# Attention with one combined query-key weight, scaled input as keys, and value products over 128 rows

**Profiler page.** One profiled execution on the slowest core, in us unless ns is written; L12 is line 12 of the kernel. 1 busy time (PEld: TensorE's weight loads), 2 busy tenths in 40 slices (PEclk: granted clock), 3 DMA queues, 4 the chain that ended last, 5 costly groups with the idle time before them and its releaser, 6 DMA issues. The chain is left out here.

```text
span 3307.4 us, 153264 instructions
## 1 busy us (share of the span) xinstructions
PE 2983.3 (90%) x64309; PEld 2539.7 (77%) x64309; DVE 1901.8 (58%) x10240; ACT 2053.7 (62%) x6842; POOL 827.7 (25%) x1449
## 2 busy tenths in 40 slices
PE   0799999999999999999999996999999997777685
PEld 0799999999999999999999995666666665555331
DVE  6455555555555555555555554667667676666114
ACT  3577777777777777777777773555555554544100
POOL 0223232323232323223232322322222221121000
PEclk9999999999999999999999997999999998888658
DMA  5000000000000000000000000111111111121578
GB/s 228 3 5 5 5 5 5 5 5 5 5 4 5 5 5 5 5 5 4 5 5 5 4 5 24 65 52 40 51 52 52 52 39 65 78 90 64 193 244 317
DMA packets 73236, 149.72 MB, mean 45 GB/s; under 512 B 25504, under 2 KB 31072, under 8 KB 72416
## 3 DMA queue, kind: packets, MB, share of 16 engines
q1 hardware_dynamic: 59920, 120.43, 10.1%
q10 hardware_dynamic: 10320, 11.09, 1.1%
q0 software_dynamic: 2304, 8.39, 0.6%
HBM read 96.22 MB, written 26.48 MB: 37 GB/s over the span
## 5 line engine op out<-in xcount | busy, mean ns | idle before, releaser
L574 DVE CUSTOM_DVE_ANT_1 h_parts<-ps_ta,h_parts 128x64 f16<-128x64 f32 x1024 | 230.1, 225 | 646.4 <-ACT ps_ta L494 635.7
L414 PE MATMUL ps_ha<-h_parts,w_hi 128*128 128x32 f16 x8192 | 519.5, 177 | 0.1
L492 ACT ACTIVATE h_parts<-ps_ha,z_undo 128x64 f16<-128x64 f32 x1024 | 319.3, 312 | 317.0 <-PE ps_ha L414 280.8
L414 PE MATMUL ps_ha<-h_parts,w_lo 128*128 128x32 f16 x8192 | 514.8, 176 | 0.0
L414 PE MATMUL ps_hb<-h_parts,w_lo 128*128 128x32 f16 x8192 | 514.7, 176 | 0.0
L414 PE MATMUL ps_hb<-h_parts,w_hi 128*128 128x32 f16 x8192 | 514.5, 176 | 0.0
L414 PEld LDWEIGHTS ps_ha<-h_parts,w_hi 128*128 128x128 f16 x8192 | 395.0, 96 | 62.4 <-issue 52.3
L414 PE MATMUL ps_ha<-h_parts,w_hi_s 128*128 128x32 f16 x8192 | 369.5, 176 | 0.6 <-DVE none L574 0.6
L414 PE MATMUL ps_hb<-h_parts,w_hi_s 128*128 128x32 f16 x8192 | 359.6, 176 | 0.0
L414 PEld LDWEIGHTS ps_hb<-h_parts,w_hi 128*128 128x128 f16 x8192 | 349.7, 96 | 0.0
L414 PEld LDWEIGHTS ps_ha<-h_parts,w_lo 128*128 128x128 f16 x8192 | 349.7, 96 | 0.0
(11 more groups left out here) (265 smaller groups left out, 8333.2 us busy)
## 6 DMA issues: line engine op xcount, KB each, us to landing
w<-in_w SPq DMA_DIRECT2D x32, 1024.0 KB
x_sb<-in_x SPq DMA_DIRECT2D x8, 2048.0 KB, 22.8
r_b<-s_ln SPq DMA_DIRECT2D x32, 512.0 KB, 3.5
mr_b<-s_ln SPq DMA_DIRECT2D x32, 512.0 KB, 4.8
xs<-x_sb SPq DMA_DIRECT2D x32, 512.0 KB, 3.0
out_y<-x_sb SPq DMA_DIRECT2D x32, 512.0 KB, 6.5
s_wn<-wn POOLq DMA_DIRECT2D x16, 512.0 KB, 3.6
wn_c<-s_wn ACTq DMA_DIRECT2D x16, 512.0 KB, 5.8
```

What stands on the lines that cost most here:

```text
L414: ins = nc.tensor.matmul(ps_h[half][i][:, p, m % 2, s // 2, :], w[:, k, m * 128:(m + 1) * 128], hx[q][:, k, r, :], start=False, stop=last, ...
L492: nc.scalar.activation(h_hi[p][:, 2 * half:2 * half + 2, s, :], z, ACT.Tanh, scale=z_undo[:, 0:1]).then_inc(hi_ready[half], 1)
L574: nc.vector.tensor_tensor_reduce(h_lo[p][:, 2 * half:2 * half + 2, s, :], h[half][:], h_hi[p][:, 2 * half:2 * half + 2, s, :], H_SCALE, -3 ...
```

**Timings so far.**

| what | before |
|---|---|
| median of 3 runs | 3311.03 us (3310.95 to 3313.47) |
| profiled execution | 3309.28 us, its span 3307.4 us |
| attention, first to last `nm` instruction (L1129) | 2075.4 to 2756.8 us, 256 tiles |
| busy in 100 us of attention (2200 to 2300) | PE 94.47, PEld 67.32, DVE 70.20, ACT 52.18, POOL 28.44 |
| the same, 2500 to 2600 | PE 94.59, PEld 68.23, DVE 69.83, ACT 52.03, POOL 27.03 |
| granted TensorE clock in both | 1.00 |

**Computes.**

```python
x = x + _L0_conv_ref(_gn(x), ...)
t = _to_tokens(x)
t = t + _L1_attn_ref(_ln_t(t), ...)      # _ln_t: (v - mean) / sqrt(var + eps) over the 128 channels
t = t + _L1_ffn_ref(_ln_t(t), ...)

def _L1_attn_ref(x, Wq, bq, Wk, bk, Wv, bv, Wo, bo, Ws, bs):
    mask = _sparse_mask(S, _spike_indicators(x, Ws, bs))   # window of 128, every 64th key, first 4 keys
    Q = x @ Wq + bq
    K = x @ Wk + bk
    V = x @ Wv + bv
    scores = jnp.einsum('bid,bjd->bij', Q, K) * scale
    scores = jnp.where(mask[None, :, :], scores, -jnp.inf)
    w = jax.nn.softmax(scores, axis=-1)
    out = jnp.einsum('bij,bjd->bid', w, V)
    return out @ Wo + bo
```

**Patch.** Keys are no longer projected. Wq Wk^T is formed once (`wa`), so that a query times the scaled input gives the score; what the key bias adds to a query's whole row falls out of the softmax, and the mean of a token is taken care of by weights whose rows have their mean subtracted. Each key tile holds the scaled input, laid out as 19 global and 128 own keys per block, so that a tile's 275 keys lie next to each other. The value weights get one more column (129), which gives the row term used for the exponential's bias. The 19 rows of probabilities for the global keys are transposed as part of a 128-wide block, and the global values are padded with zero rows to 128.

```diff
@@ build_mask: Wq, Wk, Wv loaded, each row's mean subtracted, products formed once
+                ch.step(v.tensor_reduce(w_mean[:], w_t[:], AX_X, ALU.add))
+                ch.step(v.tensor_scalar(w_mean[:], w_mean[:], 1.0 / C, None, ALU.mult))
+                for k in range(3):
+                    ch.step(v.tensor_scalar(w_t[:, k, :], w_t[:, k, :], w_mean[:, k:k + 1], None, ALU.subtract))
...
@@ pe_proj: seven pieces become five
-                if kind in "qk":
-                    last = nc.tensor.matmul(bank[:], (wq if kind == "q" else wk)[:], ln[:, h * 512:(h + 1) * 512])
-                elif kind == "v":
...
+                if piece < 2:
+                    last = nc.tensor.matmul(bank[:], wa[:], lk[p][:, 4 * piece:4 * piece + 4, NG:])
                 else:
-                    pe.wait_ge(lng_ready, b + 1)
-                    pe.wait_ge(v_evac, 3 * b + 1)
-                    last = nc.tensor.matmul(bank[0:NG, 0:C], ln_g[:], wvo[:])
+                    blocks = range(3 * (piece - 2), min(3 * (piece - 1), NQ))
+                    for n, j in enumerate(blocks):
+                        last = nc.tensor.matmul(bank[:, n * V:(n + 1) * V], lk[p][:, j, NG:], wvx[:],
+                                                start=(n == 0), stop=True, skip_group_check=True)
...
@@ pe_transpose, pe_values, act_pt
-                nc.tensor.transpose(out[:, 1, :], w[:, Q:2 * Q], ident[:])
-                nc.tensor.transpose(out[0:NG, 2, :], w[:, 2 * Q:NK], ident[:]).then_inc(t_done, 1)
+                nc.tensor.transpose(out[:, 1, :], w[:, OWN:NK], ident[:])
+                nc.tensor.transpose(out[:, 2, :], w[:, Q:2 * Q], ident[:]).then_inc(t_done, 1)
...
-                nc.tensor.matmul(out, vg[p][:], w[0:NG, 2, :], start=False, stop=True, skip_group_check=True
+                nc.tensor.matmul(out, vg[p][:], w[:, 2, :], start=False, stop=True, skip_group_check=True
                                  ).then_inc(pv_done, 1)
...
-                nc.scalar.copy(pt[i % 2][:, lo:2, :], ps_t[i % 2][:, lo:2, :])
-                nc.scalar.copy(pt[i % 2][0:NG, 2, :], ps_t[i % 2][0:NG, 2, :]).then_inc(pt_ready, 1)
+                nc.scalar.copy(pt[i % 2][:, lo:3, :], ps_t[i % 2][:, lo:3, :]).then_inc(pt_ready, 1)
...
@@ dve_before (copies of the keys of the block before) is gone; dve_mask
-                nc.vector.tensor_scalar(nm[:, c:c + 1], mx[:, c:c + 1], -SCALE, None, ALU.mult).then_inc(nm_ready, 1)
+                nc.vector.tensor_scalar(nr[:, c:c + 1], mx[:, c:c + 1], row, -SCALE, ALU.add, ALU.mult
+                                        ).then_inc(nr_ready, 1)
+                dve.wait_ge(nr_ready, n + 1)
+                nc.vector.scalar_tensor_tensor(nm[:, c:c + 1], row, SCALE, nr[:, c:c + 1], ALU.mult, ALU.add
+                                               ).then_inc(nm_ready, 1)
...
@@ GpSimd: scale and centre become one product, straight into the key tile
+                    if b >= 2:
+                        pool.wait_ge(s_done, NQ * (b - 1))
+                    nc.gpsimd.tensor_tensor(k[:, :, NG:], xb(b).rearrange("c (i q) -> c i q", q=Q),
+                                            r_b[p][:].rearrange("c (i q) -> c i q", q=Q), ALU.mult
+                                            ).then_inc(x_scaled, 1)
```

More of the change, by code:

```diff
@@ L818, in pipelined, with build_mask @@
         one(i, i // 2, i % 2)
-def build_mask(nc, d, spikes, ln_r, ln_mr, mask, wvo, bvo):
+def build_mask(nc, d, spikes, ln_r, mask, wa, bqk, wvx, bvx):
     with ExitStack() as ctx:
@@ L828, in build_mask @@
         tri = st.sb("tri", [Q, 2 * Q])
-        wv_t = st.sb("wv_t", [C, C])
+        w_t = st.sb("w_t", [C, 3, C])
+        w_mean = st.sb("w_mean", [C, 3])
         wo = st.sb("wo", [C, C])
-        bv = st.sb("bv", [C, 1])
+        bq, bk, bv = st.sb("bq", [C, 1]), st.sb("bk", [C, 1]), st.sb("bv", [C, 1])
         bv_cols = st.sb("bv_cols", [C, C])
+        bq_cols = st.sb("bq_cols", [C, C])
         ps_n = st.ps("ps_n", [Q, 2, 512])
@@ L836, in build_mask @@
         ready = st.sem("mask_inputs_ready")
+        centred = st.sem("weights_centred")
         counted = st.sem("counted")
+        products = st.sem("products_done")
         step = st.sem("mask_step")
         saved = st.sem("ln_saved")
+        LOADS = 8
         with nc.Block() as block:
@@ L844, in _ @@
                 sp.dma_start(d["s_ln"][0], ln_r[:]).then_inc(saved, 16)
-                sp.dma_start(d["s_ln"][1], ln_mr[:]).then_inc(saved, 16)
-                sp.wait_ge(saved, 32)
+                sp.wait_ge(saved, 16)
             @block.scalar
             def _(act):
-                for dst, name in ((tri, "c_tri"), (wv_t, "L1_attn_Wv"), (wo, "L1_attn_Wo"), (bv, "L1_attn_bv")):
-                    act.dma_start(dst[:], d[name]).then_inc(loaded, 16)
+                for dst, name in ((w_t[:, 0, :], "L1_attn_Wq"), (w_t[:, 1, :], "L1_attn_Wk"),
+                                  (w_t[:, 2, :], "L1_attn_Wv"), (wo[:], "L1_attn_Wo"), (bq[:], "L1_attn_bq"),
+                                  (bk[:], "L1_attn_bk"), (bv[:], "L1_attn_bv"), (tri[:], "c_tri")):
+                    act.dma_start(dst, d[name]).then_inc(loaded, 16)
             @block.tensor
@@ L859, in _ @@
                 last.then_inc(counted, 1)
[L860 to L863, removed]
+                pe.wait_ge(centred, 1)
+                nc.tensor.matmul(ps_w[:, 0, 0:C], w_t[:, 0, :], w_t[:, 1, :], start=True, stop=True,
+                                 skip_group_check=True)
+                nc.tensor.matmul(ps_w[:, 0, C:2 * C], w_t[:, 2, :], wo[:], start=False, stop=True,
+                                 skip_group_check=True)
+                nc.tensor.matmul(ps_w[:, 0, 2 * C:2 * C + 1], w_t[:, 0, :], bk[:], start=False, stop=True,
+                                 skip_group_check=True)
+                nc.tensor.matmul(ps_w[:, 0, 2 * C + 1:2 * C + 2], w_t[:, 1, :], bq[:], start=False, stop=True,
+                                 skip_group_check=True)
+                nc.tensor.matmul(ps_w[:, 1, 0:C], bv_cols[:], wo[:], start=True, stop=True, skip_group_check=True)
+                nc.tensor.matmul(ps_w[:, 1, C:C + 1], bq_cols[:], bk[:], start=False, stop=True,
+                                 skip_group_check=True).then_inc(products, 1)
             @block.vector
@@ L878, in _, with attention @@
                 ch.step(v.memset(local_bias[:, 0:FIRST], NEG))
+                own = Q + NG
                 for i in range(NQ):
[L880 to L884, removed]
-                                  key_bias[:].rearrange("p (a b) -> p a b", b=STRIDE)[:, 1:, 0])
[L886 to L891, removed]
+                    if i:
+                        v.tensor_tensor(mask[:, i, 0:Q], tri[:, 0:Q], local_bias[:, (i - 1) * Q:i * Q], ALU.add)
+                    v.tensor_tensor(mask[:, i, own:], tri[:, Q:], local_bias[:, i * Q:(i + 1) * Q], ALU.add)
+                    v.tensor_copy(mask[:, i, Q:Q + FIRST], key_bias[:, 0:FIRST])
+                    v.tensor_copy(mask[:, i, Q + FIRST:own],
+                                  key_bias[:].rearrange("p (a b) -> p a b", b=STRIDE)[:, 1:, 0])
+                dve.wait_ge(products, 1)
+                v.tensor_copy(wa[:], ps_w[:, 0, 0:C])
+                v.tensor_copy(wvx[:], ps_w[:, 0, C:2 * C + 1])
+                v.tensor_copy(bqk[:], ps_w[:, 0, 2 * C + 1:2 * C + 2])
+                v.tensor_copy(bvx[:], ps_w[:, 1, 0:C + 1])
+def attention(nc, d, x_sb, mask, wa, bqk, wvx, bvx):
     NK = 2 * Q + NG
+    OWN = Q + NG
+    V = C + 1
     LAG_T, LAG_V = 2, 3
@@ L900, in attention @@
         st = Store(nc, ctx)
-        wq, wk = st.sb("wq", [C, C]), st.sb("wk", [C, C])
-        bq, bk, bo = st.sb("bq", [C, 1]), st.sb("bk", [C, 1]), st.sb("bo", [C, 1])
+        bo = st.sb("bo", [C, 1])
         ident = st.sb("ident", [128, 128])
[L904 to L907, removed]
+        r_b = [st.sb(f"r_b{p}", [C, L]) for p in range(2)]
+        lk = [st.sb(f"lk{p}", [C, NQ, OWN]) for p in range(2)]
         qt = [st.sb(f"qt{p}", [C, L]) for p in range(2)]
-        kt = [st.sb(f"kt{p}", [C, NQ, NK]) for p in range(2)]
-        vt = [st.sb(f"vt{p}", [Q, NQ, C]) for p in range(2)]
-        vg = [st.sb(f"vg{p}", [NG, C]) for p in range(2)]
+        vt = [st.sb(f"vt{p}", [Q, NQ, V]) for p in range(2)]
+        vg = [st.sb(f"vg{p}", [Q, C]) for p in range(2)]
         pr = [st.sb(f"pr{i}", [Q, NK]) for i in range(4)]
         pt = [st.sb(f"pt{i}", [Q, 3, Q]) for i in range(2)]
-        mx, nm, den, rden, rv = (st.sb(n, [Q, 2 * NQ]) for n in ("mx", "nm", "den", "rden", "rv"))
+        mx, nr, nm, den, rden, rv = (st.sb(n, [Q, 2 * NQ]) for n in ("mx", "nr", "nm", "den", "rden", "rv"))
         ps_p = [st.ps(f"ps_p{i}", [128, 512]) for i in range(2)]
@@ L921, in attention @@
         waits_apart = st.sem("attn_waits_apart")
[L922 to L925, removed]
+        bc_loaded = [st.sem(f"ln_factors_loaded{p}") for p in range(2)]
+        x_scaled = st.sem("x_scaled")
```

(177 more changed lines are left out.)

64 lines of the change are left out of this document (16 added, 48 removed).

**Estimate beforehand.** TensorE was taken to bound attention; with less TensorE work, VectorE's loop and a stall, a sample falls from 21.3 to about 18.4 us, times 32 is 93 us less: 3218 us, 8 in 10 between 3176 and 3240 us.

**Outcome.** Change in run time: -2.4%.

The changed kernel takes 3231.4 us (median of four runs, 3227.51 to 3236.77) against 3312.25 us of the kernel before on the same chip: a ratio of 0.9757, interval 0.9745 to 0.9768, so 81 us less. The profiled execution has a span of 3231.0 us against 3307.4 us, 76.4 us less.

The account below looks back on a forecast made before the run.

Parts of the forecast that it names:

- The value product and the one ahead of it: Attention, every tile: 19-row product plus its predecessor become 128-row products of about 0.23 us each, saving 2.2 us a sample.
- TensorE's work falls to 16.1 us: Attention, per sample: without key projection (1.9 us) and 19-row products (2.2 us), TensorE's own work is about 16.1 us.
- VectorE's loop sets the pace in tiles 7, 0 and 1: Attention iterations without a projection piece: mask, maximum and normalise, plus a dependent instruction of about 0.2 us, put samples near 17 us.
- The new instruction will stand behind GpSimd's product: Attention, tile 7: VectorE's added instruction stalls some 1.6 us during GpSimd's 2.35 us product, giving about 18.4 us a sample.
- The clock: Attention: TensorE's clock falling in gaps, claimed only within the slower-kernel case of 22 us a sample; slower had chance 0.02.
- Outside attention nothing moves: Around attention: extra weight work of about 3 us is about offset by attention's shorter start; the recurrent layer doesn't move.
- The way to a slower kernel: Attention: VectorE stalls cover two tiles' exponentials per sample and TensorE's clock falls; 22 us a sample, kernel 3333 us, slower 0.02.

**Why the prediction was right, and what it missed.**

The main cause of the measured 81 us is that TensorE, which bounded attention, has 4.8 us less work in a sample: before, it was busy 20.5 us of 21.6 us in a sample, after, 15.6 us of 18.5 us in a sample at full clock. Both parts of that count. The kernel before, with the 128-row value products alone, took 3257.4 us instead of 3308.3 us. The changed kernel with nearly as much TensorE work added in tiles 2 and 3 as the key projection had cost took 3276.0 us instead of 3231.4 us. The second cause is what holds the gain down: GpSimd's 2.35 us product stops VectorE in the tile before TensorE needs it, and TensorE's clock falls behind the gap in 18 of 30 samples. With the same product in eight short pieces the changed kernel took 3179.2 us, 52 us less.

Step by step:

- *The value product and the one ahead of it fall from 0.73 us to 0.45 us a tile, 2.2 us a sample.* The prices of the two products are right (0.44 us after), but the step left out that what follows a 19-row product is 0.10 us late too. TensorE's saving was 3.1 us a sample: its busy time grew from 15.62 to 18.70 us when the 19 rows were put back in the kernel whose GpSimd product was split. The time of a sample grew by only 2.3 us in that run, from 17.33 to 19.64 us, since TensorE waited 0.8 us less for VectorE. That 2.2 us and 2.3 us agree is luck.
- *TensorE's work falls to 16.1 us.* It fell from 20.5 to 15.6 us. The 0.10 us behind each of eight 19-row products is the part left out.
- *VectorE's loop sets the pace in tiles 7, 0 and 1, near 17 us without the stall.* The size is right: 17.13 us on average with the product split. TensorE then still waits for VectorE in the iterations of tiles 0 and 1, 0.81 and 0.89 us, but not in that of tile 7. That the added dependent instruction is a share of it was read from the traces (VectorE's loop from mask to normalised tile goes from 1.22 to 1.48 us), and not isolated by a run.
- *The new instruction will stand behind GpSimd's product for some 1.6 us in tile 7, worth 1.4 us a sample.* The wait came as forecast, with a slightly smaller price: the instruction stood for 1.57 us, ending with the product, and taking the stall away turned samples of 18.54 us at full clock into samples of 17.33 us, 1.2 us less. The Trainium skill, page "SBUF — State Buffer", section "Who interferes with whom", says that a VectorE instruction with two inputs in on-chip memory and a GpSimd instruction that reads it exclude each other, and that the later one is blocked until the earlier is done. The trace agrees: the one ends at 2321.54 us and the other at 2321.53 us.
- *The clock.* This is the term that was missed. I had it only in the way to a slower kernel, and left it out of the sum. The granted clock, 1.00 before, is 0.93 to 0.95 in the windows of attention after. The mean of samples 2 to 31 is 19.13 us, where those at full clock took 18.54 us: 0.59 us a sample, 18 us in all. With the gap of 2 us gone, in the kernel with the split product, it is 1.00 again.
- *Outside attention nothing moves.* In the profiled executions it became 3 us longer. That is within what this time varies by: the stretch behind attention, whose code is the same in all, took between 541 and 555 us in the eight profiles.

The forecast for attention was 18.4 us a sample and 93 us less; it became 18.8 us and 80 us less. The missing 13 us are a sum of three: the clock took 18 us that were not in the forecast and VectorE's loop 4 us more than forecast, and the stall cost some 9 us less. So the clock is larger than the whole miss, and that the total came so near is in part luck.

The way to a slower kernel that was named, stalls with a falling clock, is real, but in these runs it made the kernel slower only with the 19-row products. With those put back in the changed kernel, a gap of 1.7 us was followed by some 17 us at half the clock in the sample shown, the mean granted clock of attention was 0.75, and the kernel took 3454 us, slower than before. Without the gap, the same 19-row products ran at 1.00 and the kernel took 3248.8 us. So the 128-row form is worth 70 us where the clock holds and 223 us in the kernel with the gap. Why a fall lasts so much longer with the 19-row products in the stream was not settled, nor why one gap is followed by a fall and another is not.

**What to carry to other kernels.**

Once the busiest engine loses work, ask which engine sets the pace of each iteration: here work added in tiles 2 and 3 reached the time in full, while tiles 0 and 1, where TensorE waits for VectorE, hid a part. A long GpSimd instruction held up VectorE until it ended; in pieces it did not, although GpSimd took longer (3.41 us instead of 2.35 us), while starting it one tile later only moved the stall to another instruction and cost 23 us. Price a gap in TensorE's work with the clock that follows it. And compare samples of one kind: the mean over all 32, with its shorter first and last sample, lies 0.27 us above a sample at full clock, where the mean of the 30 whole samples lies 0.59 us above it.

**What the runs showed of the hardware.**

- A float32 product over 19 rows of 128 columns took 0.41 us until the next and held the 128-row product ahead of it to 0.32 us; over 128 rows both took 0.22 us. What followed it was late too: a 512-column product took 0.97 us until the next behind 19 rows and 0.86 us behind 128. The Trainium skill, page "TensorE: Matmul & The Clock Gate", section "Why this matters for your kernels", says that a single product over 32 rows takes the same time as one over 128. In this stream, a 19-row product between products over 128 rows, the measurement differs, by 70 us over the kernel, and the measurement decides.
- Not only VectorE's two-tensor instructions wait for GpSimd: its one-tensor float32 multiplication of 128x275 took 2.48 us instead of 0.36 us when it was issued 0.02 us after a 2.34 us GpSimd product began. The Trainium skill's page "SBUF — State Buffer", in the same section as above, counts this kind of instruction among those that can take the shared port; the trace agrees.
- With GpSimd pieces of about 0.43 us VectorE was hardly held up: the longest new instruction was 0.176 us against 1.842 us, and the longest normalisation 0.52 us, where 0.36 us is usual.
- The granted clock fell to 0.50 after a TensorE gap of 2.08 us for about 3.5 us with 128-row products around it, and after one of 1.69 us for about 17 us with 19-row ones, TensorE being busy without a break in both. It did not fall after every such gap: 12 of 30 samples of the changed kernel ran at 1.00, with the same gap of some 2 us. In the kernel before with 128-row value products, gaps of 1.4 to 1.7 us left it at 1.00.
